# The sum of squares over a chunk's eight tiles: three halving adds on GpSimd in place of one strided reduce on VectorE

## The chip, the cores and the metric

The kernel runs on one core of a Trainium2 chip. The metric is the device time of one execution, in microseconds (us). Three runs of the kernel before took 1212.05, 1212.11 and 1212.35 us, so the median is 1212.11 us. Everything below that tells where time goes is read from one profiled execution.

## The reference

One layer: an adaptive layer norm, a Mamba-2 mixer (in-projection, short convolution, chunked scan, gated RMS norm, out-projection), a second adaptive layer norm, and a gated feed-forward part with 2:4 sparsification. The sequence has 2048 rows of 512 features; the mixer's inner width is 1024. Cut to what the change touches:

```python
y = (Y_diag + Y_off).reshape(b, l, NHEADS, HEADDIM) + x * D_skip[None, None, :, None]
y = y.reshape(b, l, D_INNER)                                   # D_INNER = 1024
y = y * jax.nn.silu(z)
yg = y.reshape(b, l, NGROUPS, D_INNER // NGROUPS)              # NGROUPS = 1
yg = yg * jax.lax.rsqrt(jnp.mean(yg * yg, axis=-1, keepdims=True) + EPS)
y = yg.reshape(b, l, D_INNER) * norm_w
return y @ out_proj_w.T
```

The mean of `yg * yg` over 1024 features of each row is the sum that the change makes in another way.

## The kernel before, in words

The program has three stages one after the other: the projection stage (to about 284 us of the profile), the scan stage (to about 672 us) and the feed-forward stage (the rest). The change is in the scan stage alone.

The scan stage goes over 16 chunks of 128 rows. In a chunk the gated result `y` lies with features on the partitions: 8 tiles (`CT`) of 128 features x 128 rows, so the mean over 1024 features is a sum over 8 tiles and over 128 partitions. ScalarE squares `y` into `ysq` (L1129, semaphore `y_squared`). VectorE adds the eight tiles into `ysum`, 128x128 (L1040, `squares_summed`), by one `tensor_reduce` that reads `ysq` with the tile index innermost, so with a stride of 128 elements. TensorE sums over the partitions by a matmul with a column of ones (L1205, `rms_ready`), VectorE scales (L1047, `rms_step`), GpSimd takes the power -1/2 (L900, `rms_inverted`), and VectorE multiplies the out-projection by it (L1074, into `x1`).

Each engine has its own queue, written out by hand in the code's order and run strictly in that order; semaphores tie the queues together. The body of chunk c does the scan of chunk c, prepares chunk c+1 and finishes chunk c-1. `over_chunks` calls the body 16 times, 12 of them from a loop of six turns. The steps that the prediction speaks of, in body c:

- VectorE: scale the carried part (`yoff`, L987), the low half of y of chunk c-1 (`y_l`, L1036), the masked product (`cbm`, L967), then four products `M <- M * cbm` for chunk c+1 (L975), the reduce between the second and the third of them (L1040), the new state (L1001), the mean square (L1047), `g_l` (L1065), `xdt` of chunk c+1 (L981), `x1` (L1074), its statistics (L1053, L1056), and then the gating in two halves (L1020 and L1028) with the centring `xn_s` (L1060) between them.
- GpSimd: wait for the segment matmuls of chunk c+1 (`seg_read`), `step_h` for chunk c+2 (L882), the power for the rms (L900), `step_l` (L886), the power for the second norm (L892, L895), `faded` (L915), `xdl` (L908), and `dx` (L877). `step_h` is made only for c up to 13.
- TensorE: the carried part (L1222), the transposes of x1 (L1214), segments 0 and 1 of chunk c+1 (L1176, L1178), the states (L1236), segments 2 and 3, then `project_out` of chunk c-1: 18 matmuls of the out-projection, the matmul with ones (L1205), which waits for `squares_summed`, then `turn_x` of chunk c+1 (L1186), eight transposes that wait for `state_made`, then the last 6 matmuls. In the queue the matmul with ones stands ahead of `turn_x`. After that come the products of chunk c (L1256, L1259).
- ScalarE: y's high half (L1124), exponentials of segments (L1099), the squares (L1129).

Of the kernel before, what the change touches and what calls it, by code (L numbers as in the profile page):

```python
# [20 lines left out]
ALU = mybir.AluOpType  # L21
ACT = mybir.ActivationFunctionType
AX = mybir.AxisListType
# [9 lines left out]
CT = DI // P  # L33
# [5 lines left out]
NCH = L // P  # L39
# [693 lines left out]
def scan_stage(nc, sem, sb0, ps, x, xz_dram, x1_dram, gT_dram, ident, upto, after_r, ones, neghalf, eps,  # L733
               modcol, dt, mx, gT_h, gT_l, raw, w_gu):
    with ExitStack() as st:
        def sb(name, shape, dt=F32):
            return sb0(name, shape, dt, st)
# [17 lines left out]
        ysq = sb("ysq", [P, CT, P])  # L755
        ysum = sb("ysum", [P, P])
# [22 lines left out]
        with nc.Block() as block:  # L779
# [9 lines left out]
            def turn(c, r):  # L789

                return c // 2 if isinstance(c, int) else (c - r) // 2
# [15 lines left out]
            def by_head(ap, width):  # L807
                return ap.unsqueeze(2).broadcast_to([P, NH, width])

            def over_chunks(eng, body):  # L810

                body(0, 0, False, False, True)
                body(1, 1, True, False, True)
                with eng.Fori(0, NCH // 2 - 2) as i:
                    body(i * 2 + 2, 0, True, True, True)
                    body(i * 2 + 3, 1, True, True, True)
                body(NCH - 2, 0, True, True, True)
                body(NCH - 1, 1, True, True, False)
# [52 lines left out]
            @block.gpsimd  # L871
            def _(pool):

                def skip_part(c, r):

                    pool.wait_ge(sem(f"xbc_loaded{r}"), turn(c, r) * 16 + 16)
                    pool.tensor_tensor(dx[:, :, :], xz[:, r, 0:CT, :], mx.dskip[:, :].unsqueeze(2).broadcast_to([P, CT, P]),  # L877
                                       ALU.mult).then_inc(sem("dx_made"), 1)

                def high_steps(c):  # L880

                    pool.tensor_tensor(step_h[:, :, :], upto[:, :].unsqueeze(1).broadcast_to([P, NH, P]),  # L882
                                       by_head(chunk_cols(mx.dA_h, c), P), ALU.mult).then_inc(sem("step_high"), 1)

                def low_steps(c):
                    pool.tensor_tensor(step_l[:, :, :], upto[:, :].unsqueeze(1).broadcast_to([P, NH, P]),  # L886
                                       by_head(chunk_cols(mx.dA_l, c), P), ALU.mult).then_inc(sem("step_low"), 1)

                def invert(c, r):

                    pool.wait_ge(sem("x1_step"), c * 2 + 2)
                    pool.tensor_tensor(rstd[:, r:r + 1], mv[:, r, 1:2], eps[:, 0:1], ALU.add)\  # L892
                        .then_inc(sem("x1_rstd"), 1)
                    pool.wait_ge(sem("x1_rstd"), c * 2 + 1)
                    pool.tensor_tensor(rstd[:, r:r + 1], rstd[:, r:r + 1], neghalf[:, 0:1], ALU.pow)\  # L895
                        .then_inc(sem("x1_rstd"), 1)

                def invert_rms(c):
                    pool.wait_ge(sem("rms_step"), c + 1)
                    pool.tensor_tensor(rms[:, :], rms[:, :], neghalf[:, 0:1], ALU.pow)\  # L900
                        .then_inc(sem("rms_inverted"), 1)

                def weigh_left(c, r):

                    pool.wait_ge(sem("x_weighed"), c + 1)
                    if not (isinstance(c, int) and c == 0):
                        pool.wait_ge(sem("states_ready"), c)
                    pool.tensor_tensor(xdl[:, :].rearrange("p (h d) -> p h d", h=NH),  # L908
                                       xdt[:, r, :].rearrange("p (h d) -> p h d", h=NH),
                                       by_head(chunk_cols(mx.left, c), HD), ALU.mult).then_inc(sem("left_weighed"), 1)  # L910

                def fade(c):

                    pool.wait_ge(sem("state_made"), c + 1)
                    pool.tensor_tensor(faded[:, :].rearrange("p (h d) -> p h d", h=NH),  # L915
                                       state[:, :].rearrange("p (h d) -> p h d", h=NH),
                                       by_head(chunk_cols(mx.whole, c), HD), ALU.mult).then_inc(sem("state_faded"), 1)

                def body(c, r, prev, prev2, nxt):
                    further = nxt and not (isinstance(c, int) and c == NCH - 2)  # L920
                    if further:
                        pool.wait_ge(sem("seg_read"), (c + 2) * 4)
                        high_steps(c + 2)
                    if prev:
                        invert_rms(c - 1)
                    if further:
                        low_steps(c + 2)
                    if prev:
                        invert(c - 1, 1 - r)
                    if nxt:  # L930
                        fade(c + 1)
                        weigh_left(c + 1, 1 - r)
                    if isinstance(c, int) and c == NCH - 2:
                        for k in range(2):
                            pool.wait_ge(sem(f"g_stored{k}"), 32 + 32 * (NCH // 4))
                        for k in range(2):
                            load_g(pool, sem, 0, k, gT_dram, gT_h, gT_l)
                    if nxt:
                        pool.wait_ge(sem("gated"), c + 1)
                        skip_part(c + 1, 1 - r)  # L940

                for half in range(2):
                    heads = slice(half * NH // 2, (half + 1) * NH // 2)
                    pool.tensor_tensor(step_l[:, heads, :], upto[:, :].unsqueeze(1).broadcast_to([P, NH // 2, P]),
                                       mx.dA_l[:, 0, heads].unsqueeze(2).broadcast_to([P, NH // 2, P]), ALU.mult)\
                        .then_inc(sem(("first_low", "step_low")[half]), 1)
                pool.wait_ge(sem("seg_read"), 4)
                low_steps(1)
                weigh_left(0, 0)
                skip_part(0, 0)  # L950
                fade(0)
                over_chunks(pool, body)
                invert_rms(NCH - 1)
                invert(NCH - 1, 1)

            @block.vector
            def _(dve):
# [27 lines left out]
                def body(c, r, prev, prev2, nxt):  # L985
                    dve.wait_ge(sem("off_ready"), c + 1)
                    dve.tensor_tensor(yoff[:, :].rearrange("p (h d) -> p h d", h=NH),  # L987
                                      pair_flat.rearrange("p (h d) -> p h d", h=NH),
                                      by_head(chunk_cols(mx.grown, c), HD), ALU.mult).then_inc(sem("off_scaled"), 1)
                    if prev:  # L990
                        low_y(c - 1)
                    if nxt:
                        mask_cb(c + 1)
                        mask_decay(c + 1, 1 - r, (0, 1))
                    if prev:
                        sum_squares(c - 1)
                    if nxt:
                        mask_decay(c + 1, 1 - r, (2, 3))
                    dve.wait_ge(sem("states_ready"), c + 1)
                    dve.wait_ge(sem("state_faded"), c + 1)  # L1000
                    dve.tensor_tensor(state[:, :], faded[:, :], pair_flat, ALU.add).then_inc(sem("state_made"), 1)  # L1001
                    if prev:
                        mean_square(c - 1)
                    if prev2:
                        split_g(c - 2, r)
                    if nxt:
                        weigh_x(c + 1, 1 - r)
                    if prev:
                        finish(c - 1, 1 - r)
                        deviation(c - 1, 1 - r)  # L1010
                    gate_y(c, r, prev)
# [22 lines left out]
                def low_y(c):  # L1034
                    dve.wait_ge(sem("y_high"), c + 1)
                    dve.tensor_tensor(y_l[:, :, :], y[:, :, :], y_h[:, :, :], ALU.subtract).then_inc(sem("y_low"), 1)  # L1036

                def sum_squares(c):
                    dve.wait_ge(sem("y_squared"), c + 1)
                    dve.tensor_reduce(ysum[:, :], ysq[:, :, :].rearrange("p t l -> p l t"), AX.X, ALU.add)\  # L1040
                       .then_inc(sem("squares_summed"), 1)

                def mean_square(c):
                    dve.wait_ge(sem("rms_ready"), c + 1)
# [38 lines left out]
                mask_decay(0, 0, range(4))  # L1083
                over_chunks(dve, body)
                low_y(NCH - 1)
                sum_squares(NCH - 1)
                mean_square(NCH - 1)
                split_g(NCH - 2, 0)
                finish(NCH - 1, 1)
# [505 lines left out]
```

## Time and profile before

| what | us |
|---|---|
| median of 3 runs | 1212.11 |
| the profiled execution, first to last instruction (its span) | 1211.4 |
| TensorE busy in it | 1097.9 (91%) |
| VectorE busy | 855.9 (71%) |
| ScalarE busy | 367.0 (30%) |
| GpSimd busy | 272.7 (23%) |

The profiled execution's own time is its span, 1211.4 us; the median of the runs is 0.7 us longer. Busy time on GpSimd lies almost wholly in the scan stage. In the chain of work that ended last, TensorE's matmuls take 43% of the span, nearly all in the feed-forward stage at the end. So the page as a whole says little about this change: it has to be read chunk by chunk in the scan stage. An instruction's row shows its start and its duration; a duration on VectorE or GpSimd that is longer than the same instruction's shortest one holds a wait inside.

### The profile page before, as it was taken

The numbers are of one execution on the slowest core, as the hardware profiler recorded it, in microseconds if no ns is written. First come the engines' busy times: TensorE is split into PE (matmuls) and PEld (weight loads), VectorE is DVE, ScalarE is ACT, GpSimd is POOL, SyncE is SP. The second block draws the span as 40 slices with busy tenths as digits, with TensorE's granted clock in tenths as the row PEclk, the third lists the DMA queues.
The fourth block names the chain that finished last, engine by engine and source line by source line (L and its number), as shares of the span: only waits on it lengthen the run. The fifth ranks groups of instructions, "written<-read, shape, count | busy, mean of one in ns | idle before, by whom it ended". The sixth has DMA issues, their size and how long they took to land. (4 is left out here: it accounts for less than half of the span.)

```text
span 1211.4 us, 14807 instructions
## 1 busy us (share of the span) xinstructions
PE 1097.9 (91%) x4918; PEld 834.5 (69%) x4918; DVE 855.9 (71%) x1137; ACT 367.0 (30%) x638; POOL 272.7 (23%) x176
## 2 busy tenths in 40 slices
PE   5999999984788888888896789999999999999998
PEld 2767888862455555555554678888888888888886
DVE  4865855687688889889886456766758485757575
ACT  3542534442122323223222332232313232323211
POOL 1100000015566676676652000000000000000000
PEclk9999999996699999999999799999999999999999
DMA  5661523253123323233226501020225250302001
GB/s 194 208 200 36 147 62 112 87 156 118 40 67 104 107 91 112 91 108 109 77 87 226 208 28 43 30 74 11 93 69 173 69 173 0 104 0 69 17 1 70
DMA packets 74926, 114.25 MB, mean 94 GB/s; under 512 B 5200, under 2 KB 46160, under 8 KB 74896
## 3 DMA queue, kind: packets, MB, share of 16 engines
q1 hardware_dynamic: 65632, 87.66, 22.8%
q0 software_dynamic: 8544, 24.91, 6.2%
q10 hardware_dynamic: 720, 1.31, 0.3%
q8 instruction: 16, 0.26, 0.1%
q14 instruction: 14, 0.11, 0.0%
HBM read 78.20 MB, written 35.65 MB: 94 GB/s over the span
## 5 line engine op out<-in xcount | busy, mean ns | idle before, releaser
L76 PE MATMUL ps<-gT_h,gu_h 128*128 128x512 f32 x512 | 200.9, 392 | 10.3 <-DVE gu_l L1412 6.8
L77 PE MATMUL ps<-gT_l,gu_h 128*128 128x512 f32 x512 | 200.9, 392 | 0.0
L78 PE MATMUL ps<-gT_h,gu_l 128*128 128x512 f32 x512 | 200.6, 392 | 0.0
L1480 DVE TENSOR_TENSOR hid<-sg,ps 128x512 f32<-128x512 f32 x64 | 43.9, 687 | 144.5 <-PE ps L78 96.2
L76 PE MATMUL ps<-hT_h,win_h 128*128 128x512 f32 (+1 forms) x304 | 123.5, 406 | 4.5 <-DVE hT_l L207 2.9
L77 PE MATMUL ps<-hT_l,win_h 128*128 128x512 f32 (+1 forms) x304 | 121.2, 399 | 0.0
L78 PE MATMUL ps<-hT_h,win_l 128*128 128x512 f32 (+1 forms) x304 | 120.1, 395 | 0.0
L76 PEld LDWEIGHTS ps<-gT_h,gu_h 128*128 128x128 f32 x512 | 97.1, 190 | 31.5 <-issue 7.1
L78 PEld LDWEIGHTS ps<-gT_h,gu_l 128*128 128x128 f32 x512 | 97.1, 190 | 20.3
L77 PEld LDWEIGHTS ps<-gT_l,gu_h 128*128 128x128 f32 x512 | 97.0, 189 | 20.2
L76 PE MATMUL ps<-dn_h,hs_h 128*128 128x512 f32 x256 | 100.0, 391 | 2.0 <-DVE hs_l L1462 2.0
L78 PE MATMUL ps<-dn_h,hs_l 128*128 128x512 f32 x256 | 99.6, 389 | 0.0
L77 PE MATMUL ps<-dn_l,hs_h 128*128 128x512 f32 x256 | 99.6, 389 | 0.0
L390 DVE SCALAR_TENSOR_TENSOR conv<-xraw,cw,conv 128x512 f32<-128x512 f32 x120 | 90.2, 752 | 4.2
L1398 ACT ACTIVATE hs_h<-hid 128x512 fp32r<-128x512 f32 x64 | 39.7, 632 | 169.5 <-DVE hid L1457 92.8
L1387 ACT ACTIVATE sg<-ps 128x512 f32<-128x512 f32 x64 | 38.1, 597 | 169.5 <-PE ps L78 169.4
L975 DVE TENSOR_TENSOR M<-M,cbm 128x512 f32<-128x512 f32 x64 | 69.4, 1124 | 5.6 <-ACT M L1099 3.9
L76 PEld LDWEIGHTS ps<-hT_h,win_h 128*128 128x128 f32 x304 | 57.9, 190 | 19.2 <-issue 4.0
L78 PEld LDWEIGHTS ps<-hT_h,win_l 128*128 128x128 f32 x304 | 57.5, 189 | 13.2
L77 PEld LDWEIGHTS ps<-hT_l,win_h 128*128 128x128 f32 x304 | 57.6, 189 | 13.0 <-issue 1.0
L882 POOL TENSOR_TENSOR step_h<-upto,dA_h 128x2048 fp32r<-128x2048 f32 x14 | 55.4, 3955 | 38.9 <-PE ps L1178 38.9
L1342 POOL DMA_DIRECT2D out<-acc x3 | 2.3, 763 | 265.7 <-DVE acc L1470 265.7
(170 smaller groups left out, 2085.2 us busy)
## 6 DMA issues: line engine op xcount, KB each, us to landing
xz_scratch<-stage SPq DMA_DIRECT2D x72, 256.0 KB, 2.3
ffn_raw<-w_gu SPq DMA_DIRECT2D x32, 512.0 KB, 3.3
xz<-xz_scratch SPq DMA_DIRECT2D x16, 640.0 KB, 4.2
xz<-xz_scratch SPq DMA_DIRECT2D x16, 512.0 KB, 3.5
ffn_raw<-w_down SPq DMA_DIRECT2D x16, 512.0 KB, 4.2
win_raw<-w_in SPq DMA_DIRECT2D x8, 580.0 KB, 5.2
xblk<-x POOLq DMA_DIRECT2D x4, 1024.0 KB, 7.4
wm<-w_mod POOLq DMA_DIRECT2D x4, 1024.0 KB, 6.2
```

The source lines that it names most:

```text
L76: pe.matmul(out, lh, rh, start=(start and i == 0), stop=False)
L77: pe.matmul(out, lh, rl, start=False, stop=False)
L78: last = pe.matmul(out, ll, rh, start=False, stop=(stop and i == n - 1))
L390: dve.scalar_tensor_tensor(out=u, in0=xraw[:, t, k:k + TB], scalar=cw[:, t, k:k + 1], in1=u, op0=ALU.mult, op1=ALU.add).then_inc(sem("conv ...
L882: pool.tensor_tensor(step_h[:, :, :], upto[:, :].unsqueeze(1).broadcast_to([P, NH, P]), by_head(chunk_cols(mx.dA_h, c), P), ALU.mult).then ...
L975: dve.tensor_tensor(m, m, cbm[:, :].unsqueeze(1).broadcast_to([P, 4, P]), ALU.mult)\
L1342: pool.dma_start(out[rows, :, :].rearrange("t p n -> p t n"), acc[:, g * TT:(g + 1) * TT, :])\
L1387: act.activation(sg[:, j % 2, :], gate_bank[j % 2], ACT.Silu).then_inc(sem("gate_silu"), 1)
L1398: act.activation(hs_h[:, j, :], hid[:, j, :], ACT.Copy).then_inc(sem("hs_high"), 1)
L1480: dve.tensor_tensor(hid[:, j, :], sg[:, j % 2, :], up_bank[j % 2], ALU.mult)\
```

## The change

The reduce leaves VectorE's queue. GpSimd gets three additions in its place: tiles 0-3 plus tiles 4-7 (512 elements a partition), then 0-1 plus 2-3 (256), then 0 plus 1 into `ysum` (128). Each waits for the one before it, by the new semaphore `squares_step`. They stand behind `step_h` and ahead of the power for the rms. The last of them also waits until TensorE has read the `ysum` of the chunk before (`rms_ready`).

```diff
+                def sum_squares(c):
+
+                    pool.wait_ge(sem("y_squared"), c + 1)
+                    for level, n in enumerate((CT // 2, CT // 4)):
+                        pool.tensor_tensor(ysq[:, 0:n, :], ysq[:, 0:n, :], ysq[:, n:2 * n, :], ALU.add)\
+                            .then_inc(sem("squares_step"), 1)
+                        pool.wait_ge(sem("squares_step"), c * 2 + level + 1)
+                    if not (isinstance(c, int) and c == 0):
+                        pool.wait_ge(sem("rms_ready"), c)
+                    pool.tensor_tensor(ysum[:, :], ysq[:, 0, :], ysq[:, 1, :], ALU.add)\
+                        .then_inc(sem("squares_summed"), 1)
@@ GpSimd's body: high_steps(c + 2), then
                     if prev:
+                        sum_squares(c - 1)
                         invert_rms(c - 1)
@@ GpSimd, behind the chunks
+                sum_squares(NCH - 1)
                 invert_rms(NCH - 1)
@@ VectorE's body
                         mask_decay(c + 1, 1 - r, (0, 1))
-                    if prev:
-                        sum_squares(c - 1)
                     if nxt:
                         mask_decay(c + 1, 1 - r, (2, 3))
-                def sum_squares(c):
-                    dve.wait_ge(sem("y_squared"), c + 1)
-                    dve.tensor_reduce(ysum[:, :], ysq[:, :, :].rearrange("p t l -> p l t"), AX.X, ALU.add)\
-                       .then_inc(sem("squares_summed"), 1)
@@ VectorE, behind the chunks
-                sum_squares(NCH - 1)
```

GpSimd's queue before, in the loop over chunks, from `step_h` on (a row is the line in the program, the operation, output and inputs; `waits` names semaphores):

```order
L882 ISA [waits seg_read]
L882 TENSOR_TENSOR step_h<-upto,dA_h 128x2048
L900 TENSOR_TENSOR rms<-rms,neghalf 128x1 [waits rms_step]
L886 REGISTER_ALU
L886 TENSOR_TENSOR step_l<-upto,dA_l 128x2048
```

The same place after the change:

```order
L882 ISA [waits seg_read]
L882 TENSOR_TENSOR step_h<-upto,dA_h 128x2048
L902 TENSOR_TENSOR ysq<-ysq 128x512 [waits y_squared]
L904 ISA
L902 TENSOR_TENSOR ysq<-ysq 128x256 [waits squares_step]
L904 REGISTER_ALU
L907 TENSOR_TENSOR ysum<-ysq 128x128 [waits rms_ready,squares_step]
L912 TENSOR_TENSOR rms<-rms,neghalf 128x1 [waits rms_step]
L886 REGISTER_ALU
L886 TENSOR_TENSOR step_l<-upto,dA_l 128x2048
```

Three additions now stand between `step_h` and the power for the rms (L900 before, L912 now).

VectorE's queue before, in the loop, from the low half of y to the mean square:

```order
L1036 TENSOR_TENSOR y_l<-y,y_h 128x1024 [waits y_high]
L964 REGISTER_ALU
L966 REGISTER_ALU [waits cb_ready]
L967 TENSOR_TENSOR cbm<-ps,upto 128x128 [waits M_ready]
L973 REGISTER_ALU [waits cb_masked]
L975 TENSOR_TENSOR M<-M,cbm 128x512 [waits seg_exp]
L973 REGISTER_ALU
L975 TENSOR_TENSOR M<-M,cbm 128x512 [waits seg_exp]
L1040 TENSOR_REDUCE ysum<-ysq 128x128 [waits y_squared]
L973 REGISTER_ALU [waits cb_masked]
L975 TENSOR_TENSOR M<-M,cbm 128x512 [waits seg_exp]
```

The same place after the change (the third product and the fourth are the last two L989 rows):

```order
L1048 TENSOR_TENSOR y_l<-y,y_h 128x1024
L978 REGISTER_ALU
L980 REGISTER_ALU
L981 TENSOR_TENSOR cbm<-ps,upto 128x128
L987 REGISTER_ALU
L989 TENSOR_TENSOR M<-M,cbm 128x512
L987 REGISTER_ALU
L989 TENSOR_TENSOR M<-M,cbm 128x512
L987 REGISTER_ALU
L989 TENSOR_TENSOR M<-M,cbm 128x512
L987 REGISTER_ALU
L989 TENSOR_TENSOR M<-M,cbm 128x512
```

The four products now follow each other with nothing between them.

## Rows read from the trace of the kernel before

**Rows 1.** Busy time in 331 to 626 us: length, then each engine, clock, DMA.
```profile
331.00:626.00 295.00, 254.16 (x1279) 166.88 (x1278) 257.93 (x277) 80.02 (x156) 196.24 (x105) 0.95 0.30 94
```

**Rows 2.** TensorE's waits, 340 to 620 us: total us, times, longest.
```profile
PE ps L1186 <- DVE state L1001: 26.2, 12, 2.2
```

**Rows 3.** Timeline of one chunk: start, duration, engine, line, operation, [idle before, releaser].
```profile
551.70 1.30 DVE L975 TENSOR_TENSOR M<-M,cbm 128x512 f32<-128x512 f32 x2
...
552.45 1.11 ACT L1099 ACTIVATE M<-ps 128x512 f32<-128x512 f32 x2
552.46 4.01 POOL L882 TENSOR_TENSOR step_h<-upto,dA_h 128x2048 fp32r<-128x2048 f32 x1 [2.16 <-PE ps L1178]
...
552.91 2.02 DVE L1040 TENSOR_REDUCE ysum<-ysq 128x128 f32<-128x1024 f32 x1
...
554.86 2.76 DVE L975 TENSOR_TENSOR M<-M,cbm 128x512 f32<-128x512 f32 x2
...
556.09 0.42 PEld L1205 LDWEIGHTS ps<-ones,ysum 128*128 128x128 f32 x2
556.32 0.28 PE L1205 MATMUL ps<-ones,ysum 128*128 128x1 f32 x2
557.54 1.21 DVE L1001 TENSOR_TENSOR state<-faded,ps 128x1024 f32<-128x1024 f32 x1
558.67 0.15 DVE L1047 TENSOR_SCALAR rms<-ps 128x1 f32<-128x1 f32 x1
...
558.81 1.09 PE L1186 MATMUL ps<-ident,xz 128*128 128x128 f32 x8 [2.21 <-DVE state L1001]
```

**Rows 4.** The same timeline ten us earlier, VectorE and GpSimd in turn.
```profile
542.37 1.90 POOL L915 TENSOR_TENSOR faded<-state,decays 128x1024 f32<-128x1024 f32 x1
...
543.19 1.62 DVE L1028 TENSOR_TENSOR y<-dx,xz 128x512 f32<-128x512 f32 x1 [0.19 <-DVE dx L1020]
...
544.23 2.34 POOL L908 TENSOR_TENSOR xdl<-xdt,left 128x1024 f32<-128x1024 f32 x1
...
544.74 2.12 DVE L1060 TENSOR_SCALAR xn_s<-x,mv_s,rstd_s 128x512 f32<-128x512 f32 x1
```

**Rows 5.** Durations by line, VectorE: ns min/median/max, first and last start.
```profile
L975 DVE TENSOR_TENSOR M<-M,cbm x64: 677/691/3921, 290.1 to 623.1; 128x512 f32<-128x512 f32 x64
L1040 DVE TENSOR_REDUCE ysum<-ysq x16: 1898/2026/2040, 327.9 to 655.2; 128x128 f32<-128x1024 f32 x16
```

**Rows 6.** Durations by line, GpSimd, the same columns.
```profile
L344 POOL TENSOR_TENSOR wo_l<-win_raw,wo_h x4: 1262/1286/1628, 261.6 to 271.3; 128x512 fp32r<-128x512 f32 x4
L892 POOL TENSOR_TENSOR rstd_s<-mv_s,eps x16: 181/190/192, 338.7 to 665.7; 128x1 f32<-128x1 f32 x16
L886 POOL TENSOR_TENSOR step_l<-upto,dA_l x15: 3599/3602/4052, 284.4 to 604.9; 128x2048 fp32r<-128x2048 f32 x15
```

**Rows 7.** Windows of one us: the clock stands third from the end.
```profile
355.00:356.00 1.00, 0.21 (x1) 0.22 (x2) 1.00 (x3) 0.00 (x0) 0.12 (x1) 0.85 0.00 0
356.00:357.00 1.00, 1.00 (x6) 1.00 (x6) 0.40 (x1) 0.00 (x0) 1.00 (x2) 0.50 0.00 0
...
425.00:426.00 1.00, 1.00 (x9) 1.00 (x10) 0.51 (x1) 0.00 (x0) 1.00 (x2) 1.00 0.00 0
```

**Rows 8.** Starts of the state update, chunks 1, 5, 6, 7 and 13.
```profile
333.11 1.21 DVE L1001 TENSOR_TENSOR state<-faded,ps 128x1024 f32<-128x1024 f32 x1
...
423.63 1.21 DVE L1001 TENSOR_TENSOR state<-faded,ps 128x1024 f32<-128x1024 f32 x1
445.40 1.21 DVE L1001 TENSOR_TENSOR state<-faded,ps 128x1024 f32<-128x1024 f32 x1
468.13 1.21 DVE L1001 TENSOR_TENSOR state<-faded,ps 128x1024 f32<-128x1024 f32 x1
...
602.66 1.21 DVE L1001 TENSOR_TENSOR state<-faded,ps 128x1024 f32<-128x1024 f32 x1
```

**Rows 9.** VectorE's timeline behind the last chunk.
```profile
662.40 0.16 DVE L1047 TENSOR_SCALAR rms<-ps 128x1 f32<-128x1 f32 x1 [5.34 <-PE ps L1205]
```

## The prediction

> **What bounds the kernel now.** I first read busy time by stage, because the change touches only the scan. Over 295 us of it VectorE is busy 257.93 us (87%), TensorE 254.16 (86%) and GpSimd 196.24 (67%), at a mean clock of 0.95 [rows 1]. No engine is full, so what matters is who waits for whom. Second, TensorE's waits: the one of size stands before the transposes of `turn_x` (L1186), which wait 2.2 us in each chunk for VectorE's state update (L1001) [rows 2]. Third, the timeline of one chunk, to see what that update waits for [rows 3]. VectorE runs without a gap from the first M product at 551.70 through the reduce at 552.91 and two more M products to the state update, which ends at 557.54 + 1.21 = 558.75; TensorE goes on at 558.81.
>
> A reader who stops here expects the reduce's 2.02 us back in each chunk. The row after it says no. Two M products take 2.76 us at 554.86, where two took 1.30 at 551.70, and one alone takes 0.69 [rows 3, 5]. The extra time is a wait inside the instruction. GpSimd's `step_h` runs from 552.46 to 556.47; call that end E. The pair ends at 557.62, and since the second follows the first by 1.30 - 0.69 = 0.61, the third product ended at 557.01, 0.54 behind E. The same is seen ten us earlier: y (L1028), asked for at 543.19, ends at 544.81, 0.54 after `faded` ended at 544.27 [rows 4]. So a VectorE product that reads two operands from SBUF doesn't run while a GpSimd instruction does. It works the other way round too: `xdl` starts at 544.23 while y runs and takes 2.34 us, though 1024 elements take about 1.90 (half of L886's way from 0.19 to 3.60 [rows 6]); it really began 0.13 before y's end. And they take turns: y waited for `faded`, `xdl` got in behind y, and `xn_s`, queued right behind y, waited for `xdl` and took 2.12 us [rows 4]. The reduce is different: it ran 552.91 to 554.93, in the middle of `step_h`, in its usual 2.03 us [rows 3, 5]. It has one input, and it costs nothing while `step_h` holds the third product back.
>
> The Trainium skill, "SBUF — State Buffer", in its specifications and its section on port contention, gives this a rule: the port pair that VectorE and GpSimd share is locked for a whole instruction, by a VectorE instruction with two SBUF inputs too, and `tensor_reduce` never takes it on trn2. The trace agrees in each of the three points above.
>
> **What goes.** 16 reduces of 2.03 us [rows 5]. In 13 chunks (c = 1 to 13) `step_h` follows, and the third M product can't end before E + 0.54 whether it is queued at 552.9 or at 554.9: its exponential is ready at about 553.0 [rows 3], when `step_h` (held by the second product till about 552.87, since 4.01 - 3.60 = 0.41) already has the port. The gain on the state update is nothing. Behind the chunks VectorE waits 5.34 us for TensorE after the last reduce [rows 9], so it gives nothing there. That leaves two, in the bodies of c = 14 and 15, where there is no `step_h`: there the additions run early and the reduce's time is free, but the additions take turns with the products again; I count 0.
>
> **What comes.** Three additions on GpSimd behind `step_h`. The trace has no such addition. The nearest row is `wo_l` (L344): two full SBUF inputs, 512 elements, 1.26 us; with the 0.19 us of a one-element instruction (L892) that is 2.09 ns an element, so 1.26, 0.73 and 0.46 us for 512, 256 and 128. From below, L886 with broadcast inputs gives (3.60 - 0.19) / 2048 = 1.67 ns an element: 1.04, 0.62 and 0.40. From above, L344's longest, 1.63, scales all three by 1.29: 1.63, 0.94, 0.59 [rows 6]. I take the first, for its inputs are alike.
>
> The Trainium skill, "GPSIMD Engine Reference", section on performance against the Vector engine, has an add of 2048 elements at 4497 ns, 2.2 ns an element: by that page an estimate of 1.1 us for the first addition. Its engine selection also leaves a reduce along the free dimension to VectorE. No run here shows that pair yet.
>
> **The path, from E = 556.47.** M3 ends 557.01. The first addition, waiting since E, starts at 557.01 - 0.13 = 556.88 and ends 558.14. M4, which now loses its turn, ends 0.54 later, 558.68 (557.62 before). The state update starts 0.08 before that and ends at 559.81, 1.06 later than before. The second addition waits for M4: 558.55 to 559.28. The third follows after some 0.06 (the gap from the state's end to the transposes): 559.34 to 559.80. TensorE has the matmul with ones in its queue ahead of `turn_x`; now it is late, since `squares_summed` comes at 559.80 in place of 554.93. Its loads and matmuls took from 556.09 to 556.60, 0.51 us. So the transposes start at about 560.3 in place of 558.81, +1.5 us, and the mean square (L1047), which waited for VectorE at 558.67, waits for TensorE until about 560.4, +1.7. Behind the mean square GpSimd's power and `step_l` stand, then `faded`, which y waits for; behind the transposes `xdt` and the rest of the out-projection. Both paths shift, nothing between has slack of that size, and I take 1.6 us a chunk: 13 x 1.6 = 20.8 us.
>
> With the cheap prices and no turns lost: E + 1.04 + 0.06 + 0.62 + 0.06 + 0.40 = E + 2.18, with the matmul E + 2.7 against E + 2.34 now, +0.34, so 4.4 us in all. With the dear ones: first addition until 558.51, M4 559.05, second 558.92 to 559.86, third until 560.51, transposes 561.0, +2.2, 29 us in all. Below zero is excluded by the two queues: the additions stand behind `step_h` and ahead of the transposes, and would have to end by E + 1.8 with both waits.
>
> **The clock.** TensorE's granted clock falls from 1.0 (2.4 GHz) to 0.5 (1.2 GHz) about when that 2.2 us wait ends, in 8 of these 13 chunks; in chunk 2 it falls in 355 to 356 us and stays low at 356, while in chunk 5 it stays at 1.0 [rows 7]. From state to state it is 445.40 - 423.63 = 21.77 us with the full clock and 468.13 - 445.40 = 22.73 with a low stretch; over twelve chunks it is (602.66 - 333.11) / 12 = 22.46 [rows 8]. So low stretches cost 12 x 0.69 = 8.3 us now, in 7 of the twelve, 1.2 us each. A wait of 3.7 us in place of 2.2 gives the clock more reason to fall: in all 13 it would be 5 x 1.2 = 6 us more; but where it falls early in the wait less of the low stretch has work in it. I take +3; the ends are +6 and -9.6 (no low stretch at all).
>
> **Sum.** 20.8 + 3 = 23.8 us on the profile's 1211.4 gives 1235.2; runs are 0.7 us longer: 1236.
>
> **Rivals.**
> 1. The turn goes to VectorE: M4 runs straight behind M3 and ends at 557.62 as now, the first addition runs 557.49 to 558.75, the second from 558.81 to 559.54, the third until 560.06, the transposes start at 560.6, +1.75: 23 + 3, 1238 us. For it: two M products in a row at 551.70 took 1.30, with `step_h` asking only in the second. Against it: rows 4. The time hardly differs.
> 2. The additions are cheap and cost M4 nothing: +0.34 to +0.9 a chunk, 4 to 12 us, and with the clock up to 3 more: about 1221. For it: L886's rate. Against it: L344's.
> 3. VectorE's freed time counts: if `step_h` did not hold M3, the state would end 2 us earlier. That is worth nothing while the matmul with ones waits for the additions in front of the transposes; it leads to case 2.
> 4. Faster: rival 2's cheap additions (+4.4), and the changed rhythm takes the waits out of the places where the clock falls, -9.6: 1207 us. It decides from the point where each chunk pays under 9.6 / 13 = 0.74 us. Against it: a longer wait comes before each place where the clock falls now.
>
> **Chances.** Forecast 0.70, rival 1 0.10, rivals 2 and 3 0.15, rival 4 0.04, something that leaves it unchanged 0.01. The range runs from rival 2 to the dear prices with a fuller clock cost, without the last of both ends: 1219 to 1248. A measurement tells 0.2%, 2.4 us, from no change. Faster 0.04, same 0.02, slower 0.94.
>
> **What would show it.** Right: three GpSimd additions of about 1.3, 0.7 and 0.5 us behind `step_h`, the first and second longer by a wait for VectorE; one of the last two M products at 1.7 to 2 us although `step_h` is over; TensorE waiting about 3.7 us before the matmul with ones, with the addition into `ysum` as releaser in place of L1001; state to state about 24 us. Wrong: the transposes still released by the state update, M products of 0.69 us behind E, a clock that no longer falls, or additions under 1 us.

## The result, and the profile after

The changed kernel takes 1237.3 us (median of 4 runs, 1236.75 to 1239.22) against 1212.08 us for the kernel before on the same chip (4 runs, 1210.45 to 1212.35): a ratio of 1.0216, 95% interval 1.0201 to 1.0230, so 2.2% slower, or 25.2 us. The forecast was 1236. The profiled execution of the changed kernel spans 1236.0 us, 24.6 more than the one before.

The page's row of busy times for the changed kernel (busy us, share of the span, instructions):

```profile
PE 1109.4 (90%) x4918; PEld 841.4 (68%) x4918; DVE 862.7 (70%) x1121; ACT 366.3 (30%) x638; POOL 323.5 (26%) x224
```

VectorE lost 16 reduces, 32 us of work, and is busy 6.8 us longer than before. That can't be work. It is wait inside instructions, and the group of the M products shows where it went (line, engine, operation, shapes, count | busy us, mean ns | idle before):

```profile
L989 DVE TENSOR_TENSOR M<-M,cbm 128x512 f32<-128x512 f32 x64 | 106.2, 1699 | 8.6 <-ACT M L1105 6.2
```

Before, the mean of these 64 was 1124 ns (69.4 us); now it is 1699 (106.2 us), 36.8 us more. VectorE's and GpSimd's timelines of one chunk in the changed kernel, from the M products on (start, duration, engine, line, operation), answer to [rows 3]:

```profile
571.26 6.98 DVE L989 TENSOR_TENSOR M<-M,cbm 128x512 f32<-128x512 f32 x4
572.01 4.01 POOL L882 TENSOR_TENSOR step_h<-upto,dA_h 128x2048 fp32r<-128x2048 f32 x1 [2.17 <-PE ps L1184]
575.99 2.84 POOL L902 TENSOR_TENSOR ysq<-ysq 128x512 f32<-128x512 f32 x2
578.16 1.21 DVE L1013 TENSOR_TENSOR state<-faded,ps 128x1024 f32<-128x1024 f32 x1
578.90 0.46 POOL L907 TENSOR_TENSOR ysum<-ysq 128x128 f32<-128x128 f32 x1
579.42 0.38 PE L1211 MATMUL ps<-ones,ysum 128*128 128x1 f32 x2 [3.39 <-POOL ysum L907]
579.66 1.07 PE L1192 MATMUL ps<-ident,xz 128*128 128x128 f32 x8
579.84 0.16 DVE L1054 TENSOR_SCALAR rms<-ps 128x1 f32<-128x1 f32 x1 [0.47 <-PE ps L1211]
```

`step_h` ends at 572.01 + 4.01 = 576.02, the E of the prediction. The four M products end at 578.24, E + 2.22, where before the last of them ended at E + 1.15. The last addition ends at 579.36, E + 3.34. TensorE's releaser has changed, as foretold: it waits for the addition (L907) in front of the matmul with ones, and the transposes follow without a wait of their own. TensorE's waits, 340 to 640 us (total, times, longest), answer to [rows 2]:

```profile
PE ps L1211 <- POOL ysum L907: 40.3, 12, 3.4
```

The state update's starts in chunks 1, 11, 12 and 13 answer to [rows 8]:

```profile
334.20 1.21 DVE L1013 TENSOR_TENSOR state<-faded,ps 128x1024 f32<-128x1024 f32 x1
...
578.16 1.21 DVE L1013 TENSOR_TENSOR state<-faded,ps 128x1024 f32<-128x1024 f32 x1
601.57 1.21 DVE L1013 TENSOR_TENSOR state<-faded,ps 128x1024 f32<-128x1024 f32 x1
626.85 1.21 DVE L1013 TENSOR_TENSOR state<-faded,ps 128x1024 f32<-128x1024 f32 x1
```

From state to state it is (626.85 - 334.20) / 12 = 24.39 us, against 22.46 before: 12 x 1.93 = 23.1 us. Chunk 1's own update is 1.1 us later, and everything from chunk 13 on adds 0.4 us (609.15 us from that row to the end of the span, 608.74 before). Together that is the 24.6 us of the span. So all but 0.4 us of the difference lies up to the state update of chunk 13, in the chunks where `step_h` stands ahead of the additions. The chunk from 578.16 to 601.57, the full-clock one, takes 23.41 us, 1.64 more than the 21.77 of before. The one behind it takes 25.28, and its windows show a low clock (length, TensorE, its loads, VectorE, ScalarE, GpSimd, clock):

```profile
601.00:602.00 1.00, 0.00 (x0) 0.00 (x0) 1.00 (x2) 0.00 (x0) 0.92 (x2) 0.83 0.00 0
602.00:603.00 1.00, 0.18 (x1) 0.18 (x2) 0.77 (x1) 0.00 (x0) 0.69 (x2) 0.50 0.00 0
...
608.00:609.00 1.00, 1.00 (x8) 0.52 (x9) 0.93 (x2) 0.28 (x1) 0.28 (x1) 0.76 0.00 0
```

TensorE has nothing to do at 601, the granted clock falls to 0.5 (1.2 GHz) there, and it is low until about 608.5. The clock falls at 11 of the 13 waits now, at 8 of 13 before.

### The profile page after: what moved, and what is told of

Its sections match the earlier page's. It is cut to its first block and busy times, and to the rows that moved or that the text cites. A ratio compares the mean times of both kernels' runs of the same rounds, so it can differ in the third digit from the quotient of the medians.

```text
span 1236.0 us, 14854 instructions
## 1 busy us (share of the span) xinstructions
PE 1109.4 (90%) x4918; PEld 841.4 (68%) x4918; DVE 862.7 (70%) x1121; ACT 366.3 (30%) x638; POOL 323.5 (26%) x224
## 5 line engine op out<-in xcount | busy, mean ns | idle before, releaser
L989 DVE TENSOR_TENSOR M<-M,cbm 128x512 f32<-128x512 f32 x64 | 106.2, 1699 | 8.6 <-ACT M L1105 6.2
L729 POOL DMA_DIRECT2D gT_h<-gT_scratch x4 | 3.1, 767 | 244.3 <-PE ps L78 244.3
```

The costliest lines, as they stand in the source:

```text
L729: pool.dma_start(dst[:, tiles, :, :].rearrange("p t k q -> p t (k q)"), gT_dram[part, rows, :, :].rearrange("t p n -> p t n")).then_inc(se ...
L989: dve.tensor_tensor(m, m, cbm[:, :].unsqueeze(1).broadcast_to([P, 4, P]), ALU.mult)\
```

## The experiments

All are compared with the kernel before on the same chip (its median was 1211.83 us beside the first four, 1211.28 beside the others). "State to state" is the mean distance of the state updates of chunks 1 to 13 in each profile; I also call it the period.

**1. Is the reduce hidden?** One part alone: the reduce is made to cost almost nothing, with the rest as before. It adds one tile and leaves out the other seven, so the kernel's output is wrong; only its time is of use.

```diff
-    dve.tensor_reduce(ysum[:, :], ysq[:, :, :].rearrange("p t l -> p l t"), AX.X, ALU.add)
+    dve.tensor_reduce(ysum[:, :], ysq[:, 0:1, :].rearrange("p t l -> p l t"), AX.X, ALU.add)
```

> The kernel before, with the reduce on VectorE over one tile in place of eight (the sum of squares then holds one tile of eight; everything else stays). The reduce falls from 2.03 us to some 0.3 us. Theory (the reduce lies in the shadow of step_h, which holds the third M product until 0.54 us behind its own end): the state update doesn't move, the third M product only gets longer, and the time stays within 3 us of before, 1209 to 1213. Rival (VectorE's queue sets the state update, and each microsecond out of it counts): 13 x 1.7 = 22 us less, about 1190.

Measured: 1211.37 us, ratio 0.9996 (0.9985 to 1.0008). VectorE's timeline of one chunk in this kernel:

```profile
550.21 1.29 DVE L975 TENSOR_TENSOR M<-M,cbm 128x512 f32<-128x512 f32 x2
551.42 0.28 DVE L1040 TENSOR_REDUCE ysum<-ysq 128x128 f32<-128x128 f32 x1
551.62 4.51 DVE L975 TENSOR_TENSOR M<-M,cbm 128x512 f32<-128x512 f32 x2
556.04 1.21 DVE L1001 TENSOR_TENSOR state<-faded,ps 128x1024 f32<-128x1024 f32 x1
```

The reduce shrank by 1.74 us and the next two products grew from 2.76 to 4.51, by 1.75. State to state stays 22.45 us. The rival, 22 us less, falls: taking 1.74 of the reduce's 2.02 us out of VectorE's queue is worth nothing at that place.

**2. Is the lost turn the cost?** The additions are held back until the fourth M product is done.

```diff
                     pool.wait_ge(sem("y_squared"), c + 1)
+                    if after_m:
+                        pool.wait_ge(sem("M_ready"), (c + 3) * 4)
@@ the body
-                        sum_squares(c - 1)
+                        sum_squares(c - 1, nxt)
```

> The changed kernel, with the three additions held back until VectorE's fourth M product is done, so no M product loses its turn to an addition. Theory (the end of the additions releases TensorE, and the turns only share out the same time): M4 ends 0.6 behind M3 again and the state update is 1.06 us earlier, but the last addition ends about 0.25 us later than in the changed kernel, so 13 x 0.25 = 3 us more: 1240. Rival (the turn that M4 loses is the cost): 13 x 1.06 = 14 us less than the changed kernel, 1223.

Measured: 1248.83 us, ratio 1.0304 (1.0287 to 1.0321), 11.5 us more than the changed kernel. One chunk of it:

```profile
554.20 3.98 POOL L882 TENSOR_TENSOR step_h<-upto,dA_h 128x2048 fp32r<-128x2048 f32 x1 [2.20 <-PE ps L1186]
554.89 4.43 DVE L991 TENSOR_TENSOR M<-M,cbm 128x512 f32<-128x512 f32 x2 [0.19 <-ACT M L1107]
559.25 1.21 DVE L1015 TENSOR_TENSOR state<-faded,ps 128x1024 f32<-128x1024 f32 x1
559.47 2.07 POOL L904 TENSOR_TENSOR ysq<-ysq 128x512 f32<-128x512 f32 x2 [1.30 <-DVE M L991]
561.62 0.46 POOL L909 TENSOR_TENSOR ysum<-ysq 128x128 f32<-128x128 f32 x1
562.13 0.38 PE L1213 MATMUL ps<-ones,ysum 128*128 128x1 f32 x2 [3.91 <-POOL ysum L909]
562.64 0.16 DVE L1056 TENSOR_SCALAR rms<-ps 128x1 f32<-128x1 f32 x1 [2.18 <-PE ps L1213]
```

M4 keeps its turn and the state update ends at E + 2.28 (E = 558.18) as in the kernel before, yet the time went up. So the state update and M4's turn are not the price; what is later than in the changed kernel is the end of the additions, and with it the transposes and the mean square. The size was off, 11.5 us where I had expected 3: I let the first addition begin 1.0 us behind E, as if it were queued at the port; it begins 1.29 behind, since the semaphore of M4 comes only when M4 is done. The last addition ends at E + 3.90, 0.56 later than in the changed kernel, and the mean square starts 0.64 later. State to state is 25.28, 0.89 more; what is beyond 0.64 goes with a lower clock (0.91 against 0.93 over 340 to 600 us), which this run doesn't separate.

It also gives the additions' prices, since nothing interrupts them here (by form, 340 to 640 us):

```profile
L904 POOL TENSOR_TENSOR ysq<-ysq 128x512 f32<-128x512 f32 x12 | 15.2, 1268 | 15.6 <-DVE M L991 15.6
L904 POOL TENSOR_TENSOR ysq<-ysq 128x256 f32<-128x256 f32 x12 | 8.7, 725 | 0.9
L909 POOL TENSOR_TENSOR ysum<-ysq 128x128 f32<-128x128 f32 x12 | 5.5, 456 | 0.9
```

**3. Transposes or mean square?** TensorE's matmul with ones goes behind `turn_x`.

```diff
-                    pe.wait_ge(sem("squares_summed"), c + 1)
-                    pe.matmul(ss_ps, ysum[:, :], ones[:, 0:1], ...)
                     if nxt:
                         turn_x(c + 2, r)
+                    pe.wait_ge(sem("squares_summed"), c + 1)
+                    pe.matmul(ss_ps, ysum[:, :], ones[:, 0:1], ...)
```

> The changed kernel, with TensorE's matmul with ones put behind the eight transposes in place of ahead of them. The transposes then start 0.24 us earlier (released by the state update), the matmul with ones and the mean square come about 0.9 us later. Theory (the mean square, and GpSimd's queue behind it, set the period): up to 13 x 0.9 = 12 us more than the changed kernel, 1243 to 1249. Rival (the transposes set it): 13 x 0.24 = 3 us less, 1234.

Measured: 1240.07 us, ratio 1.0239 (1.0217 to 1.0260); beside the changed kernel's 1.0216 (1.0201 to 1.0230) the intervals overlap, so at most slightly slower. In its trace the transposes start at E + 3.40 (3.64 in the changed kernel) and the mean square at E + 5.04 (3.82), and state to state is 24.58, 0.19 more:

```profile
547.62 3.98 POOL L882 TENSOR_TENSOR step_h<-upto,dA_h 128x2048 fp32r<-128x2048 f32 x1 [2.20 <-PE ps L1184]
...
555.00 1.30 PE L1192 MATMUL ps<-ident,xz 128*128 128x128 f32 x8 [3.36 <-DVE state L1013]
...
556.64 0.16 DVE L1054 TENSOR_SCALAR rms<-ps 128x1 f32<-128x1 f32 x1 [1.70 <-PE ps L1213]
```

Neither side had it right. The mean square moved 1.22 us in this chunk and the period 0.19. Two things take up a later mean square. In chunks with a low clock GpSimd waits behind `step_l` for the statistics of x1: the changed kernel's waits have "POOL rstd_s L892 <- DVE mv_s L1063", 11.1 us in 11 chunks, and here L892 follows `step_l` nearly without a wait. At full clock there is no such wait to fill, and still the one chunk of this kernel at full clock (357.99 to 381.36) takes 23.38 us, with the mean square at E + 4.74, where the changed kernel takes 23.41 with E + 3.81. The order of the turns has changed. In the changed kernel y's first half is queued 0.06 us behind `faded` and waits for it:

```profile
585.32 1.90 POOL L927 TENSOR_TENSOR faded<-state,decays 128x1024 f32<-128x1024 f32 x1
585.38 2.40 DVE L1040 TENSOR_TENSOR y<-dx,xz 128x512 f32<-128x512 f32 x1
```

With the ones behind, `faded` comes later, and y's first half runs before it in 0.69 us, in the chunk at full clock:

```profile
365.36 0.69 DVE L1040 TENSOR_TENSOR y<-dx,xz 128x512 f32<-128x512 f32 x1 [0.19 <-DVE dx L1032]
366.49 2.12 DVE L1067 TENSOR_SCALAR xn_s<-x,mv_s,rstd_s 128x512 f32<-128x512 f32 x1 [0.44 <-POOL rstd_s L895]
```

From the end of `step_l` to the end of y it is 5.59 us there, against 6.56.

**4. The same additions at another place.** They go ahead of `step_h` in GpSimd's queue.

```diff
+                    if prev:
+                        sum_squares(c - 1)
                     if further:
                         pool.wait_ge(sem("seg_read"), (c + 2) * 4)
                         high_steps(c + 2)
                     if prev:
-                        sum_squares(c - 1)
                         invert_rms(c - 1)
```

> The changed kernel, with the three additions ahead of step_h on GpSimd in place of behind it. M3 and M4 then wait for additions only; the state update and the transposes come about 1.8 us earlier than in the kernel before, but step_h ends 3.2 us later, and the power for the rms, step_l and faded behind it come about 0.8 us later than before. Theory (GpSimd's queue from step_h to faded now sets the period): 13 x 0.8 = 10 us over before, 1222. Rival (only the wait of TensorE at the transposes counts): 13 x 1.8 = 23 us under before, 1189.

Measured: 1204.60 us, ratio 0.9936 (0.9919 to 0.9952): faster than the kernel before, and 32.7 us faster than the changed one with the same instructions. The expectation missed by 17 us. One chunk:

```profile
546.42 4.14 DVE L990 TENSOR_TENSOR M<-M,cbm 128x512 f32<-128x512 f32 x4
547.38 2.63 POOL L902 TENSOR_TENSOR ysq<-ysq 128x512 f32<-128x512 f32 x2 [2.37 <-ACT ysq L1136]
550.10 0.79 POOL L907 TENSOR_TENSOR ysum<-ysq 128x128 f32<-128x128 f32 x1
550.49 1.21 DVE L1014 TENSOR_TENSOR state<-faded,ps 128x1024 f32<-128x1024 f32 x1
550.85 3.61 POOL L882 TENSOR_TENSOR step_h<-upto,dA_h 128x2048 fp32r<-128x2048 f32 x1
551.69 3.32 DVE L1073 TENSOR_TENSOR g_l<-g,g_h 128x512 fp32r<-128x512 f32 x1
551.75 1.09 PE L1193 MATMUL ps<-ident,xz 128*128 128x128 f32 x8 [0.42 <-DVE state L1014]
...
555.38 3.60 POOL L886 TENSOR_TENSOR step_l<-upto,dA_l 128x2048 fp32r<-128x2048 f32 x1
...
558.48 1.06 DVE L1041 TENSOR_TENSOR y<-dx,xz 128x512 f32<-128x512 f32 x1
```

The four products now wait for short additions (4.14 us for all four, 6.98 in the changed kernel) and TensorE waits 0.42 us for the state update. `step_h` still blocks something, `g_l` for 3.3 us, but nothing behind that is late. `step_l` ends 12.56 us behind the start of the products, where it was 11.70 before: the 0.86 us that I counted are there. What I had not counted: y's first half (L1041) now runs ahead of `faded`, right when `step_l` ends, and no longer waits for `faded` as in [rows 4]. The waits for `faded` and `xdl` fall on the instructions behind it, the centring and y's second half. From the end of `step_l` to the end of y it is 5.68 us, against 6.56 in the full-clock chunks of the kernel before: 0.88 less, which pays for the 0.86. So it is 21.77 us from state to state in nearly every chunk, what the kernel before takes at full clock; no run gives a reason why the two sums agree. What this kernel gains over the one before is the clock, which is 1.00 over 375 to 600 us; that its waits of TensorE are shorter is seen (at most 1.64 us in the chunk from 528.72 to 550.49), that this keeps the clock up wasn't tried by itself here. So the additions on GpSimd are not dear as such. Behind `step_h` they cost 1.64 us a chunk at full clock, ahead of it nothing.

**5 and 6. The clock by itself.** Extra matmuls into columns of PSUM that nobody reads (`spare_ps`) fill TensorE's wait, eight in the kernel before (the code below), twelve in the changed one.

```diff
                     three_pass(pe, out_bank, parts[:6], stop=False)
+                    if nxt:
+                        for _ in range(8):
+                            pe.matmul(spare_ps, upto[:, :], ones[:, :], start=True, stop=True)
```

> The kernel before, with eight extra matmuls (128x128, into columns of PSUM that nobody reads) in TensorE's queue between the first six parts of the out-projection and the matmul with ones, where TensorE waits 2.2 us anyway. They keep it busy and fit into the wait. Theory (the low clock behind that wait costs 8.3 us in twelve chunks): no low stretches, each chunk 21.77 us as those at full clock, 1212 - 8 = 1204, up to 1 us more from the bodies with a short wait. Rival (the low clock is hidden by other waits, or doesn't come from the wait): 1212 or, where the matmuls are in the way, more.

> The changed kernel with twelve such matmuls in the same place (its wait is 3.4 us). Theory: each chunk 23.45 us as the two at full clock in its trace (mean 24.39), so 12 x 0.94 = 11 us less: 1226; what remains over the kernel before with its own extra matmuls is the additions' price at full clock, 13 x 1.68 = 22 us. Rival (the change's price is mostly the clock): the two kernels with extra matmuls lie within 10 us of each other.

Measured: 1204.19 us, ratio 0.9943 (0.9925 to 0.9961), and 1225.61 us, ratio 1.0114 (1.0088 to 1.0140). The windows of both over 340 to 600 us have a clock of 1.00; the first line is the kernel before, the second the changed one, each with extra matmuls:

```profile
340.00:600.00 260.00, 241.37 (x1350) 165.05 (x1349) 238.09 (x251) 73.80 (x144) 181.88 (x95) 1.00 0.31 100
```

```profile
340.00:600.00 260.00, 235.69 (x1352) 162.93 (x1352) 236.39 (x222) 67.55 (x132) 204.90 (x123) 1.00 0.29 95
```

State to state is 21.76 and 23.42 us. Both theories hold and both rivals fall: the low clock cost 7.1 us before and 11.7 in the changed kernel (against its 1237.3 us, which were not measured beside this run), and with the clock taken out the change still costs 12 x 1.66 = 20 us in twelve chunks, 21.4 by the medians. Of the 25.2 us, then, about 21 are the additions and about 4 the clock: 3.8 as 25.2 less 21.4, 4.6 as 11.7 less 7.1, and medians of one kernel differ by up to 0.8 us between the sets of runs.

**7. The same three additions on VectorE,** in place of the reduce and at its place.

```diff
-    dve.tensor_reduce(ysum[:, :], ysq[:, :, :].rearrange("p t l -> p l t"), AX.X, ALU.add)
+    for level, n in enumerate((CT // 2, CT // 4)):
+        dve.tensor_tensor(ysq[:, 0:n, :], ysq[:, 0:n, :], ysq[:, n:2 * n, :], ALU.add)\
+            .then_inc(sem("squares_step"), 1)
+        dve.wait_ge(sem("squares_step"), c * 2 + level + 1)
+    dve.tensor_tensor(ysum[:, :], ysq[:, 0, :], ysq[:, 1, :], ALU.add)
```

> The kernel before with the three halving additions on VectorE, at the place of the reduce; GpSimd's queue as before. Theory (a VectorE instruction with two SBUF inputs waits for step_h, the reduce does not): the first addition ends 0.54 behind step_h, the others and both M products follow, state update and mean square 1.2 to 1.3 us later in 13 chunks, 1228 to 1232. Rival (their own durations count: some 0.7 + 0.4 + 0.3 = 1.4 us against the reduce's 2.0): 13 x 0.6 = 8 us less, 1204.

Measured: 1236.14 us, ratio 1.0211 (1.0187 to 1.0236).

```profile
569.61 4.01 POOL L882 TENSOR_TENSOR step_h<-upto,dA_h 128x2048 fp32r<-128x2048 f32 x1 [2.17 <-PE ps L1182]
...
570.07 4.56 DVE L1041 TENSOR_TENSOR ysq<-ysq 128x512 f32<-128x512 f32 x2
574.66 0.29 DVE L1044 TENSOR_TENSOR ysum<-ysq 128x128 f32<-128x128 f32 x1
574.87 1.29 DVE L975 TENSOR_TENSOR M<-M,cbm 128x512 f32<-128x512 f32 x2
576.08 1.21 DVE L1001 TENSOR_TENSOR state<-faded,ps 128x1024 f32<-128x1024 f32 x1
```

Two additions take 4.56 us here, because they wait for `step_h`. The state update ends at E + 3.67, 1.39 later than before, a little over the 1.2 to 1.3 expected, and the full-clock chunk that ends here (552.91 to 576.08) is 23.17 us, 1.40 over 21.77. The rest of the miss is the clock: the mean is 24.36. So the reduce's virtue was not its engine: it runs beside `step_h`, and additions with two inputs don't, on VectorE (1236.14 us) as little as on GpSimd (1237.3). One input is not the whole condition. `xn_s` (L1060) reads one tensor and two values per partition, takes 0.54 us at its shortest, and took 2.12 waiting for `xdl` [rows 4], while the statistics of x1, with one tensor too, took their usual 0.69 us beside `step_l` in experiment 4 (at 556.84). Which one-input instructions wait wasn't tried.

**8. Is what waits on VectorE beside `step_h` free?** In the kernel of experiment 4, `xdt` goes ahead of `g_l`.

```diff
-                    if prev2:
-                        split_g(c - 2, r)
                     if nxt:
                         weigh_x(c + 1, 1 - r)
+                    if prev2:
+                        split_g(c - 2, r)
```

> The kernel with the additions ahead of step_h (e4_adds_first), with xdt (L996, one input from PSUM) ahead of g_l (two SBUF inputs) on VectorE. There g_l sat 3.3 us behind step_h and xdt behind it. Theory (the period of 21.77 us is GpSimd's queue and its turns with VectorE from step_h to the next squares, and what waits on VectorE beside step_h is free): x1 comes some 0.5 us earlier, but GpSimd's next step, the power of the second norm, waits for step_l anyway: within 3 us of 1204. Rival (VectorE's queue sets the period): 13 x 0.5 to 13 x 1.2 us less, 1189 to 1198.

Measured: 1203.06 us, ratio 0.9947 (0.9924 to 0.9971). `g_l` falls from 3.32 to 0.87 us and state to state is 21.70, with 21.78 or so in all chunks but the first and the last of the twelve (20.85 and 21.68):

```profile
550.41 1.22 DVE L996 TENSOR_TENSOR xdt<-ps,dt 128x1024 f32<-128x1024 f32 x1 [1.23 <-PE ps L1193]
551.55 0.87 DVE L1073 TENSOR_TENSOR g_l<-g,g_h 128x512 fp32r<-128x512 f32 x1
...
556.37 0.63 POOL L892 TENSOR_TENSOR rstd_s<-mv_s,eps 128x1 f32<-128x1 f32 x1
```

A wait of 2.4 us was taken off VectorE for nothing; GpSimd's L892 still starts when `step_l` ends, at 556.40. Experiments 4, 5 and 8 are three versions that beat both kernels, by 0.5 to 0.6% over the one before, and can't be told from one another.

## Why the prediction was right, and where its terms were off

- **What bounds the kernel.** That the reduce runs in the shadow of `step_h` is shown by experiment 1: state to state 22.45 us with the reduce almost gone, 22.46 with it. That VectorE's two-input instructions and GpSimd's exclude each other is shown by the durations: M3 takes 3.9 us behind the short reduce of experiment 1, and two additions take 4.56 in experiment 7, at the place where the reduce ran in its usual 2.03. Experiment 7 changes the operation along with the number of inputs, so it doesn't show which of the two decides.
- **Prices of the additions.** 1.26, 0.73 and 0.46 us were taken from one row with like inputs and the one-element instruction [rows 6]; measured 1.268, 0.725 and 0.456. The lower bound's rate, from broadcast inputs, would have been 20% short.
- **The path.** Foretold M4 at E + 2.21, the last addition at E + 3.33, the mean square at about E + 3.9; measured E + 2.22, E + 3.34, E + 3.82. The transposes were foretold at E + 3.8 and came at E + 3.64, because the first of them overlaps the matmul with ones. That term was 1.5 and measured 1.3; the mean square's was 1.7 and measured 1.62. The 1.6 a chunk lay between the two terms, and the period at full clock grew by 1.64, so it went with the mean square.
- **"Nothing between has slack of that size."** This step was half right. At full clock it held: the chunk grew by 1.64 us, 1.07 of it between the end of y and the next state update (10.43 against 9.36) and 0.56 between the state update and the end of `step_l` (6.42 against 5.86), with 6.56 between the end of `step_l` and the end of y in both. But the two paths aren't equally tight: experiment 3 put the mean square 1.22 us later and the transposes 0.24 earlier, and the period grew by 0.19. In low-clock chunks GpSimd waits up to 1.5 us for x1's statistics, and there how much of the shift each path gives wasn't separated.
- **The clock.** +3 us, by a price of 1.2 us each for more falls, less what lies early in the wait. Experiments 5 and 6 give 3.8 to 4.6 by the medians; the two profiles give 12 x 0.94 = 11.3 us of low clock against 8.3, so 3.0. The forecast let the wait grow to 3.7 us; it grew to 3.4.
- **Rival 1** (M4 keeps its turn) is close to what experiment 2 did, but for the later start of the first addition (E + 1.29 against E + 1.02). It was said to hardly change the time; with a semaphore it costs 11.5 us more, and the state update, which it moved back to E + 2.28, gained nothing. **Rival 3** fell with experiment 1. **Rivals 2 and 4** needed additions cheaper than measured.
- **The bodies of chunks 14 and 15** were counted at 0; the trace has +0.4 us for all behind the state update of chunk 13.

What I had not seen at all before experiment 4 is that the same additions, one place earlier in the queue, make the kernel faster than the one before. The prediction's own rows held it: GpSimd waits 2.16 us in front of `step_h` [rows 3], and additions put there are short. In the trace of experiment 4 the third M product takes 1.59 us and the fourth 1.22, so they wait 0.9 and 0.5 us for additions, where in the chunk of [rows 3] the third waited 1.5 for `step_h` (2.16 less 0.69) and in the changed kernel 3.2 (3.91 less 0.69).

The Trainium skill, "SBUF — State Buffer", section "Who interferes with whom", says that a VectorE instruction with two SBUF inputs contends with a GpSimd instruction that reads SBUF, and that `tensor_reduce` never does on trn2. The traces agree: behind `step_h` M3 takes 3.9 us in experiment 1, and the short reduce beside `step_h` 0.28. The Trainium skill, "GPSIMD Engine Reference", section "Performance versus the Vector engine", has 4497 ns for an add of 2048 elements, 2.2 ns an element; by that an estimate for 512 elements is 1.13 us, and the trace has 1.268.

## What to carry to other kernels

Work that was moved here from VectorE to GpSimd was not moved out of VectorE's way, because its neighbours read two operands from SBUF: it added turns. Before moving an instruction, look what its successor waits for; here the successor's wait ended 0.54 us behind a GpSimd instruction whether the reduce was there or not. And the place in the receiving queue counted more than the work: behind the 3.6 us instruction the three additions cost 25 us, ahead of it they cost nothing at full clock, and the clock no longer fell, which gave the 7 us over the kernel before.

## What the runs showed that I had not expected

A strided `tensor_reduce` costs twice what its element count suggests: 2.03 us for 1024 elements and 0.28 for 128, so 1.95 ns an element, where `y_l` at its shortest takes 1.217 us for 1024 elements and an M product 0.677 for 512, so 1.05 ns an element. Whether the stride is the cause wasn't tried.

In the kernel before, the clock fell about when a TensorE wait of 2.2 us ended in 8 of 13 chunks, and eight matmuls of no use in that wait made the kernel 7.1 us faster (0.9943, 0.9925 to 0.9961).
